# The feed-forward stage as one stream: the convolution on ScalarE, VectorE and GpSimd, the second product woven between the chunks of the first

**Profile.** How to read it: one execution, slowest core, us unless ns; L and a number is a source line. 1 busy time by engine, 2 the same in 40 slices (tenths; PEclk the granted TensorE clock), 3 DMA queues, 4 the chain that set the end, 5 groups by cost and what they waited for, 6 DMA issues and landing times.

```text
span 1044.2 us, 20849 instructions; the slowest of 8 cores (1033.6 to 1044.2 us)
## 1 busy us (share of the span) xinstructions
PE 914.7 (88%) x6324; PEld 549.4 (53%) x6324; DVE 749.5 (72%) x1315; ACT 572.8 (55%) x1175; POOL 130.3 (12%) x154
## 2 busy tenths in 40 slices
PE   2799499998999776762897999999999999999986
PEld 1344145554556332321675748667585766848532
DVE  4774258886753477776588969789787978979763
ACT  1234378886789377786564607447192653908300
POOL 3220000000000376663000000000000000000000
PEclk9899799999999889886898999999999999999988
DMA  9973977887832388683662602002020110102021
GB/s 204 245 186 109 254 187 218 255 233 217 223 85 42 142 273 275 225 265 132 223 197 89 226 14 82 21 22 82 2 82 21 67 37 22 62 1 83 1 81 41
DMA packets 61358, 136.33 MB, mean 131 GB/s; under 512 B 21954, under 2 KB 28354, under 8 KB 61252
## 3 DMA queue, kind: packets, MB, share of 16 engines
q1 hardware_dynamic: 55668, 126.52, 38.6%
q0 software_dynamic: 5584, 8.49, 5.5%
HBM read 118.31 MB, written 25.17 MB: 137 GB/s over the span
## 4 chain that ended last, share of the span: by engine, by line
PE 49%; DVE 1%; issue 1%; DVEq 0%; ACT 0%; POOLq 0%; ACTq 0%
PE pA L1121 22%; PE pM L1158 21%; PE pC L1136 6%; PE pC L1147 0%; DVE apar L1338 0%; DVE Hi L1313 0%; DVE x2re L1283 0%; DVE x4b L1289 0%; DVE H2q L1307 0%; DVE st L1270 0%; PE pC L1142 0%; ACT Hs L1214 0%; PE pC L1143 0%; DVE sxB L1393 0%; DVEq L1066 0%
## 5 line engine op out<-in xcount | busy, mean ns | idle before, releaser
L1121 PE MATMUL pA<-x3w,w1r 128*128 128x258 bf16 x2048 | 259.9, 276 | 0.0
L1158 PE MATMUL pM<-B2all,H2q 128*128 128x512 fp8e4 x1024 | 227.5, 382 | 5.2 <-DVE x4b L1289 5.1
L1121 PEld LDWEIGHTS pA<-x3w,w1r 128*128 128x128 fp8e4 x2048 | 200.4, 98 | 33.1
L1158 PEld LDWEIGHTS pM<-B2all,H2q 128*128 128x128 bf16 x1024 | 100.7, 98 | 124.9 <-issue 9.6
L1201 ACT CAST Ab<-pA 128x258 bf16<-128x258 f32 x256 | 94.9, 374 | 93.0 <-PE pA L1121 85.9
L470 ACT ACTIVATE Ex<-pS,negC 128x384 bf16<-128x384 f32 (+1 forms) x256 | 129.1, 568 | 30.3 <-PE pS L366 30.2
L1338 DVE TENSOR_REDUCE apar<-Hs 128x256 f32<-128x2048 f32 x32 | 117.4, 3670 | 6.7 <-ACT Hs L1214 5.5
L1204 ACT ACTIVATE Hs<-pA,cws 128x256 f32<-128x256 f32 x96 | 46.1, 480 | 109.8 <-DVE Hi L1313 109.8
L1214 ACT ACTIVATE Hs<-pC,cbs,mwc 128x256 f32<-128x256 f32 x160 | 91.6, 573 | 15.2 <-DVE Hi L1313 9.2
L850 PE MATMUL po<-wvs,aT 128*128 128x512 bf16 x256 | 72.2, 433 | 14.0 <-ACT aT L867 14.0
L1136 PE MATMUL pC<-Ab,diag 128*128 128x256 bf16 x480 | 79.0, 273 | 0.9 <-DVE sxB L1393 0.7
(11 more groups left out here) (144 smaller groups left out, 1235.6 us busy)
## 6 DMA issues: line engine op xcount, KB each, us to landing
wst<-w1t SPq DMA_DIRECT2D x64, 512.0 KB, 6.3
wst<-w2t SPq DMA_DIRECT2D x32, 512.0 KB, 5.8
xin<-x SPq DMA_DIRECT2D x16, 512.0 KB, 8.0
xre<-x SPq DMA_DIRECT2D x16, 512.0 KB, 4.8
x2sp<-x2f SPq DMA_DIRECT2D x16, 512.0 KB, 5.8
x2re<-w2t SPq DMA_DIRECT2D x16, 512.0 KB, 5.1
x4b<-w2t SPq DMA_DIRECT2D x16, 512.0 KB, 5.0
x2re<-x2sp SPq DMA_DIRECT2D x16, 512.0 KB, 4.7
```

Of the source, the lines that this page charges most:

```text
L1121: ins = e.matmul(pA[n % 3][:, 0:258], w1r[:, d * DH + h * 128:d * DH + (h + 1) * 128], x3w[s % 2][:, d * 260 + 1:d * 260 + 259], start=(d ...
L1158: ins = e.matmul(pM[i * 2 + ofs][:, :], H2q[sm % 2][:, h * TS + i * 128:h * TS + (i + 1) * 128], w2r[:, h * D + ofs * 512:h * D + (ofs + 1 ...
```

**Old kernel.**

| what | value |
|---|---|
| time (median) | 1047.84 us |
| the profiled execution: its time / its span on the slowest core | 1046.05 us / 1044.2 us |
| busy share of the span: PE, DVE, ACT, POOL | 88%, 72%, 55%, 12% |
| first matmul of the feed-forward stage starts | 500.3 us |
| 560 to 600 us (slab 1, no second product): PE, DVE, ACT busy of 40 us | 39.94, 37.65, 26.77 us |
| 820 to 900 us (both products): PE, DVE, ACT, POOL busy of 80 us | 80.00, 68.01, 48.38, 2.07 us |
| 1000 to 1020 us (end of the last slab's quantization): PE busy of 20 us | 15.29 us |
| granted TensorE clock, 560 to 1000 us | 1.00 |

**Computes.**

```python
def bit_linear(x, w):            # act_quant: per row, 127/max|x|, rounded; weight_quant: ternary, 1/mean|w|
    return einsum('bsd,hd->bsh', act_quant(x), weight_quant(w))

h = bit_linear(layernorm(x), w1)               # 1024 -> 4096
h = depthwise_conv1d(h, conv_w, conv_b)        # 3 taps along the rows, one filter per hidden channel
h = silu(h)
x = x + layernorm(bit_linear(h, w2))           # 4096 -> 1024
```

**Patch.** The convolution no longer uses TensorE. ScalarE reads each PSUM bank twice, for the middle tap with the bias (into `Hs`) and for the left tap (into `lef`); VectorE adds the right tap straight from PSUM, which frees the bank; GpSimd adds the left tap, two chunks at a time. SiLU takes four chunks at a time. `Hs` becomes a ring of 48 chunks. From step 40 on TensorE makes one chunk of the first product and four matmuls of the second (of the slab before) in turn. The cast of the quantized values to bf16 and the scaling of the output rows move from VectorE to ScalarE, the last residual add (but for the last slab) to GpSimd, and two thirds of the second step of the w2 signs to ScalarE's Sign. The maximum is taken by fours of chunks. The building of the diagonals on GpSimd in the stage before goes away.

```diff
-                    e.tensor_tensor(dgv[:, 6 * t:6 * t + 6, :], iden6, cw3[:, 6 * t:6 * t + 6, :],
-                                    ALU.mult).then_inc(s_dg, 1)
...
-    RA = 12
-    Ab = [sb(st5, f"Ab_{i}", [128, 258], BF16) for i in range(RA)]
-    Hs = sb(st5, "Hs", [128, HCH * TS], F32)
+    LAG = 8
+    RH = 48
+    RL = 8
+    NCK = NS * HCH
+    Hs = sb(st5, "Hs", [128, RH * TS], F32)
...
+    NSTEP = NCK + HCH + LAG
+
+    def slot(n):
+        return n // HCH, n % HCH
+
+
+    def sign_step(k):
+        return 1 + k + k // 4
+
+    def sign_on_act(k):
+        return k % 3 != 2
+
+    sign_at_step = {sign_step(k): k for k in range(HCH)}
...
-                    e.wait_ge(s_aev, n - 2)
+                    e.wait_ge(s_cvd, n - 2)
...
-            def conv_chunk(n):
-                sl, h = n // HCH, n % HCH
-                e.wait_ge(s_aev, n + 1)
-                before = [c for c in range(h) if on_pe(sl * HCH + c)]
-                if before:
-                    silu_done(e, sl, before[-1:])
-                elif sl >= 1:
-                    e.wait_ge(s_sxB, sl)
-                for k in range(3):
-                    ins = e.matmul(pC[:, 0:TS], dg(k, h),
-                                   Ab[n % RA][:, k:k + TS], start=(k == 0), stop=(k == 2))
-                ins.then_inc(s_cmm, 1)
...
-            def mm2_chunk(sm, i, h):
-                if h % 4 == 0:
-                    e.wait_ge(s_h2q, sm * 8 + h // 4 + 1)
-                if sm == 0 and i == 0:
-                    e.wait_ge(s_w2t, h + 1)
-                for ofs in range(2):
+            def mm2_step(m):
+                sm, r = slot(m)
+                i = r // 16
+                for h in (2 * (r % 16), 2 * (r % 16) + 1):
+                    if h % 4 == 0:
+                        e.wait_ge(s_h2q, sm * 8 + h // 4 + 1)
+                    if sm == 0 and i == 0:
+                        if sign_on_act(h):
+                            e.wait_ge(s_sgnA, sum(sign_on_act(k) for k in range(h + 1)))
+                        else:
+                            e.wait_ge(s_sgnV, sum(not sign_on_act(k) for k in range(h + 1)))
                     if h == 0 and sm >= 1:
-                        e.wait_ge(s_x4, 4 * (sm - 1) + i * 2 + ofs + 1)
-                    ins = e.matmul(
-                        pM[i * 2 + ofs][:, :],
-                        H2q[sm % 2][:, h * TS + i * 128:h * TS + (i + 1) * 128],
-                        w2r[:, h * D + ofs * 512:h * D + (ofs + 1) * 512],
-                        start=(h == 0), stop=(h == HCH - 1))
-                if h == HCH - 1:
+                        e.wait_ge(s_yrow, 2 * (sm - 1) + i + 1)
+                    for ofs in range(2):
+                        ins = e.matmul(
+                            pM[i * 2 + ofs][:, :],
+                            H2q[sm % 2][:, h * TS + i * 128:h * TS + (i + 1) * 128],
+                            w2r[:, h * D + ofs * 512:h * D + (ofs + 1) * 512],
+                            start=(h == 0), stop=(h == HCH - 1))
+                if r % 16 == 15:
                     ins.then_inc(s_mm2, 1)
 
-            e.wait_ge(s_ws2, 16)
-            e.matmul(pM[0][:, 0:32], ones2[:, :], wsum[:, 32:64], start=True, stop=True).then_inc(s_mmm, 1)
             e.wait_ge(s_w1, 128)
-            a_chunk(0)
-            a_chunk(1)
-            e.wait_ge(s_dg, NT)
-            for s in range(NS):
-                for h in range(HCH):
-                    n = s * HCH + h
-                    if n + 2 < NCK:
-                        a_chunk(n + 2)
-                    if n == HCH:
-                        scale_transposes(0)
-                        scale_broadcast(0)
-                    if on_pe(n):
-                        conv_chunk(n)
-                if s >= 1:
-                    for i in range(2):
-                        for h in range(HCH):
-                            mm2_chunk(s - 1, i, h)
-                            if i == 0 and h == 31:
-                                scale_transposes(s)
-                            if i == 1 and h == 8:
-                                scale_broadcast(s)
-            for i in range(2):
-                for h in range(HCH):
-                    mm2_chunk(NS - 1, i, h)
+            for n in range(NSTEP):
+                s, h = slot(n)
+                if n < NCK:
+                    if s >= 1 and h == 6:
+                        scale_broadcast(s - 1)
+                    a_chunk(n)
+                    if s >= 1 and h == 4:
+                        scale_transposes(s - 1)
+                    if n == 1:
+                        e.wait_ge(s_ws2, 16)
+                        e.matmul(pM[0][:, 0:32], ones2[:, :], wsum[:, 32:64], start=True, stop=True
+                                 ).then_inc(s_mmm, 1)
+                elif n == NCK + LAG:
+                    scale_transposes(NS - 1)
+                    scale_broadcast(NS - 1)
+                if n >= HCH + LAG:
+                    mm2_step(n - HCH - LAG)
...
-            def a_evac(n):
-                sl, h = n // HCH, n % HCH
+            def taps(n):
+                s, h = slot(n)
                 e.wait_ge(s_amm, n + 1)
-                if n >= RA:
-                    conv_done(e, n - RA)
-                ins = e.copy(Ab[n % RA][:, :], pA[n % 3][:, 0:258])
-                if not on_pe(n):
-                    e.wait_ge(s_hi, (sl - 1) * 8 + h // 4 + 1)
-                    ins = e.activation(out=Hs[:, h * TS:(h + 1) * TS], in_=pA[n % 3][:, 1:1 + TS],
-                                       func=AF.Identity, bias=0.0, scale=tap(1, h))
-                ins.then_inc(s_aev, 1)
-
-            def silu(n):
-                sl, h = n // HCH, n % HCH
-                hx = Hs[:, h * TS:(h + 1) * TS]
-                conv_done(e, n)
-                if on_pe(n) and sl >= 1:
-                    e.wait_ge(s_hi, (sl - 1) * 8 + h // 4 + 1)
-                e.activation(out=hx, in_=pC[:, 0:TS] if on_pe(n) else hx, func=AF.Silu,
-                             bias=cbs[:, h:h + 1], scale=mwc[:, 0:1]).then_inc(s_silu, 1)
-
-            for s in range(NS):
-                for kind, h in act_order(s):
-                    if kind == "A":
-                        a_evac(s * HCH + h)
-                    else:
-                        silu(s * HCH + h)
+                if n >= RH:
+                    e.wait_ge(s_hi, (n - RH) // 4 + 1)
+                e.activation(out=hs(n), in_=pA[n % 3][:, 1:1 + TS], func=AF.Identity,
+                             bias=cbm[:, h:h + 1], scale=tap(1, h))
+                if n >= RL:
+                    e.wait_ge(s_lad, (n - RL) // 2 + 1)
+                e.activation(out=lef[:, (n % RL) * TS:(n % RL + 1) * TS], in_=pA[n % 3][:, 0:TS],
+                             func=AF.Identity, bias=0.0, scale=tap(0, h)).then_inc(s_aev, 1)
+
+            def silu(j):
+                e.wait_ge(s_lad, 2 * j + 2)
+                e.activation(out=hs(4 * j, 4), in_=hs(4 * j, 4), func=AF.Silu, bias=0.0,
+                             scale=mwc[:, 0:1]).then_inc(s_silu, 1)
+
+            def quant_cast(g):
+                e.wait_ge(s_hi, g + 1)
+                if g >= 16:
+                    e.wait_ge(s_mm2, 2 * (g // 8 - 1))
+                e.copy(H2q[(g // 8) % 2][:, (g % 8) * 4 * TS:(g % 8 + 1) * 4 * TS],
+                       Hi[g % 3][:, :]).then_inc(s_h2q, 1)
+
+            def row_norm(sm, i):
+                e.wait_ge(s_nbn, 2 * sm + i + 1)
+                if sm == 0:
+                    e.wait_ge(s_w2r, HCH)
+                else:
+                    e.wait_ge(s_out[i], 16 * sm)
+                for ofs in range(2):
+                    ins = e.activation(out=x4b[i][:, ofs * 512:(ofs + 1) * 512],
+                                       in_=pM[i * 2 + ofs][:, :], func=AF.Identity,
+                                       bias=nbn[:, i:i + 1], scale=rrn[:, i:i + 1])
+                ins.then_inc(s_yrow, 1)
+
+            def sign(k):
+                e.wait_ge(s_w2r, k + 1)
+                e.activation(out=w2r[:, k * D:(k + 1) * D], in_=t16f[k % 3][:, :], func=AF.Sign,
+                             saturate=False
+                             ).then_inc(s_sgnA, 1)
+
+            e.wait_ge(s_cbm, 1)
+            for n in range(NCK + HCH + 20):
+                s, h = slot(n)
+                if n < NCK:
+                    taps(n)
+                if n >= 5 and (n - 5) % 4 == 0 and (n - 5) // 4 < NCK // 4:
+                    silu((n - 5) // 4)
+                if 1 <= s <= NS and h in range(6, 22, 2):
+                    quant_cast(8 * (s - 1) + (h - 6) // 2)
+                k = sign_at_step.get(n - 1)
+                if k is not None and sign_on_act(k):
+                    sign(k)
+                if 1 <= s <= NS - 1 and h == 27:
+                    row_norm(s - 1, 0)
+                if 2 <= s <= NS and h == 18:
+                    row_norm(s - 2, 1)
+            row_norm(NS - 1, 0)
+            row_norm(NS - 1, 1)
...
+            def left_add(b):
```

(230 more changed lines are left out.)

138 lines of the change are left out of this document (11 added, 127 removed).

**After the run.** New time over old: 1.0947, so slower.

The kernel after the change takes 1148.8 us (median of 9 runs), the kernel before 1047.21 us (median of 8 beside them). The ratio is 1.0947, 95% interval 1.0907 to 1.0987: slower by 9.5%. The profiled execution spans 1142.7 us on its slowest core. (In a few executions the cores of one die show a lower granted clock, as 0.90 against 0.92 in the one of 1162.6 us, and take longer; every ratio and every range here leaves them out, and where a profile is of such an execution a core of the other die is shown.)

A forecast was written before the change was run, and what follows sets the result against it. From 500 us on TensorE was taken to bound the kernel, with ScalarE and VectorE just under it on average. Terms of 500, 76, 404, 50 and 3 summed to 1033 us; predicted 1034 us, 1008 to 1064 for 8 in 10.

The forecast's parts named there:

- start of the stage: The time before the changed stage begins, put at 500 us.
- 40 steps before the second product: Steps without a second product, paced by ScalarE and VectorE with the w2 signs at about 1.9 us each: 76 us.
- woven steps, to the last chunk: 216 steps alternating one first-product chunk with four second-product matmuls on TensorE, put at 1.87 us each: 404 us.
- tail: After the last chunk: 8 leftover steps 7, waiting for the last scale 6, 32 steps 28, last rows 9: 50 us.
- from span to time: What is added from the span to the measured time, put at 3 us.
- price of a woven step: TensorE needs 1.76 us, ScalarE and VectorE about 1.6 each, over it where quantization is bunched; put at 1.87 us.
- My rival: Long maxima, scalings and casts ahead of taps outlast three banks; step 2.05 us, time 1072 us; slower by over 2%: 0.14.

**Why the prediction was wrong.**

I forecast 1034 us; it took 1148.8. My sum had five terms; the profile after splits in the same way:

| term | forecast | measured |
|---|---|---|
| start of the stage (measured: its first middle tap) | 500 us | 499.1 us |
| 40 steps before the second product | 76 us | 87.3 us |
| woven steps, to the last chunk | 404 us (1.87 each) | 501.8 us (2.33 each) |
| tail | 50 us | 54.6 us |
| from span to time | 3 us | 1.6 us (1144.3 in the profiled execution) |

**What held.** The 160 convolutions of 0.33 us, 53 us, left TensorE. The durations of the new instructions were near the forecast (0.56 and 0.47 us for the two taps of ScalarE, 0.48 for the right tap, 1.93 for a maximum, 1.14 and 1.04 for SiLU and cast), and so was the load: in a steady slab of 74.8 us ScalarE is busy 46.8 us and VectorE 48.8, both under the 56.3 that TensorE needs.

**The step that failed** is the price of a woven step, 1.87 us, and the reason for it: I compared each engine's sum of work with TensorE's and added a little for bunching. A sum of work bounds a step only if the engines can run side by side. Here they could not. ScalarE and VectorE do their instructions in the order of the program, and the change put ScalarE's cast of the quantized values at the same step as the scaling on VectorE that it needs, and VectorE's maximum of 1.93 us in front of that scaling. So ScalarE waited for maximum and scaling, VectorE then for cast and taps, and the first three rounds of four steps in a slab's quantization took 9.6 to 11.4 us (between the starts of successive maxima) where TensorE needs 7.0. The 15 of a slab's 32 chunks in which the quantization runs took 40.0 us instead of 26.4. The Trainium skill (PSUM — Partial Sum Buffer, Engine vs sequencer instructions) calls the queues of these engines "strict FIFO"; the trace agrees: a cast kept ScalarE idle for 3.16 us, until 822.20, and the taps of a chunk that TensorE had finished at 819.5 us came only behind it, at 823.15.

**The main cause of the loss** is this coupling, and the runs show it. With each cast two steps later and nothing taken away, the kernel took 1081.4 instead of 1148.8 us: 67 of the 102 us by which it is slower than before. With the cast back on VectorE, which gives that engine 27 us more work, it took about 1088 us. With 41 us of SiLU taken from ScalarE and the order kept it took 1147.4 us, within the spread of the runs without that. The load of either engine is not the cause. Nor is the clock the main cause: I had forecast full clock, and the granted clock was 0.80 in the first 40 steps and 0.95 behind them (588.5 to 1100 us), but in 881 to 901 us, inside a slab's quantization and with the clock at 1.00, TensorE was busy for only 16.8 of 20 us. What the lowered clock adds was not measured by itself.

**The smaller terms.** Two smaller waits were not in my sum. GpSimd's copies of the halo columns stood behind its addition for the last chunk of the slab before; with the copies 16 steps earlier and nothing else changed the kernel took 1136.3 us, 12.5 us less, of the 13.8 us that TensorE had waited for them at the starts of five slabs. The Sign of w2 on ScalarE stood one step behind its scaling; placed one step later, on top of the other two moves, it gave 9 us more, and brought the first 40 steps from 87.1 to 77.4 us, near my 76. With all three moves (casts, halo copies, Sign) the kernel took about 1059 us, 1.0114 (1.0080 to 1.0149) of before: 90 of the 102 us are back. The tail was 5 us longer than forecast, and no run was made on it.

**The other side.** My rival had a step of 2.05 us by maxima, scalings and casts that hold a bank too long. The parts were the right ones, but I gave them the wrong mechanism, a queue ahead of three banks, and so too small a price: with the two engines waiting in turn, 24.9 us of VectorE's work and 25.2 us of ScalarE's, mostly one behind the other, took 40.0 us, and the step was 2.33 us.

**What stays open** is why the kernel, with all three moves, is still not faster than before though TensorE has 53 us less to do. Two parts of it can be sized. Its woven steps take 1.95 us, not 1.76, about 41 us over 215 of them; chunks 0 to 5 take 14.2 us instead of 10.6 in four of the slabs 2 to 7, and there VectorE has the maximum over seven partial results (3.24 us), the last maximum (1.92) and the final one (0.69) close together. TensorE's waits for VectorE with all three moves, from 584 us to the last chunk:

```profile
PE pA L1099 <- DVE Hs L1285: 14.4, 14, 1.6
...
PE pC L1107 <- DVE amx L1304: 9.5, 6, 1.6
```

In the two other slabs they take 15.6 and 15.5 us; there a stretch of 3.4 us at a granted clock of 0.50 falls in them (at 700.0 and 887.7 us), and in the slabs of 14.2 us none does. The other part is the first 40 steps: they take 77.4 us, where TensorE needs an estimated 40 x 0.90 = 36, another 41 us. Neither part was tried by itself.

**What to carry to other kernels.**

When work moves between engines, adding up each engine's busy time gives only a lower bound. Write down the order of each in-order engine and look for rounds that cross: where A waits for B in the same step in which B waits for A, the work of the two runs one behind the other (here a round of 9.6 to 11.4 us instead of 7.0). The cure was cheap here: let the consumer lag its producer by a step or two (the buffers were already there), and keep small copies that gate another engine's next stage out from behind long work. In this profile the sign was three engines at 62 to 80% busy, none full, and two large waits that point at each other (108.5 us of ScalarE for VectorE, 181.2 us of VectorE for ScalarE).

**What the runs showed that I had not expected.**

A maximum of two numbers per partition with a constant on VectorE took 1.00 us in seven of eight slabs after, 0.17 us in the last slab, and 0.17 us always before. VectorE, GpSimd beside it, and VectorE in the last slab, all of the kernel after:

```profile
802.22 1.00 DVE L1311 TENSOR_SCALAR vmx<-vmx 128x2 f32<-128x2 f32 x1
```

```profile
801.93 1.27 POOL L1237 TENSOR_TENSOR Hs<-Hs,lef 128x512 f32<-128x512 f32 x1 [2.16 <-DVE Hs L1285]
```

```profile
1098.89 0.17 DVE L1311 TENSOR_SCALAR vmx<-vmx 128x2 f32<-128x2 f32 x1
```

It starts while GpSimd's addition runs and ends at 803.22, with that addition at 803.20; in the last slab nothing runs on GpSimd. The Trainium skill (SBUF — State Buffer, Who interferes with whom) says that VectorE's two-port modes and GpSimd share a port pair that one holds for a whole instruction; the trace agrees, with 0.83 us lost in each of seven slabs. It says also that a VectorE instruction with at most one SBUF input outside those modes does not contend; the trace agrees as far as it goes: the scaling, with one input from PSUM, took 1.21 us in the 22 cases that ran beside an addition and 1.22 us in the 42 others. Of the 165 us of additions 80 run beside VectorE's maxima of four chunks, and only one such maximum ran without an addition beside it: 1.89 us, against 1.94 us for the seven made by the same line.

The maximum over strided chunks takes 1.93 us for 1024 elements (256 results of four), 1.9 ns each; a maximum of 1024 contiguous elements into one result in the stage before took 1.22 us. Whether the stride or the number of results makes the difference is not shown.
